# Residual and output products accumulated in the token bank, with scores and transposes moved into the value banks

## The edit

The four token banks `tok_ps` now hold a group's tokens from its token product to its join. The residual is written back into the token bank (for all groups but the last), the output products of these seven groups are added onto it, and `join` adds the output bias, which comes as a new 128 x 128 input. The bias product of these groups is gone. Scores use the value bank `kv_ps[0]`, and both kinds of transposes (of the normalised tokens, and of the second normalisation) use `kv_ps[1]`, with new waits between the users. For this the transposes and their two readers (`high_part` on ScalarE, `low_bits` on VectorE) move forward in the step, and the maximum of the last layer's weight, taken in the first steps before, moves to step 2.

```diff
-        h_ps, tr_ps, ring, kv_ps, so_ps = (bank[0], bank[4]), bank[1], bank[2:4], bank[5:7], bank[7]
-        ffn_ps = (*ring, *kv_ps, *h_ps, tr_ps, so_ps)
+        tok_ps, ring, kv_ps = (bank[0], bank[4], bank[1], bank[7]), bank[2:4], bank[5:7]
+        ffn_ps = (ring[1], tok_ps[2], *kv_ps, tok_ps[0], tok_ps[3], tok_ps[1], ring[0])
...
-            return kv_ps[1] if g.n == 2 else h_ps[g.par] if g.n < 2 else h_ps[(g.n + 1) % 2]
+            return tok_ps[g.n % 4]
 
         def scores_bank(g):
 
-
-            return h_ps[g.n % 2] if g.late() else so_ps
-
-        def swapped_bank(g):
-
-            return kv_ps[0] if g.first() else scores_bank(g)
+            return tok_ps[0] if g.last() else kv_ps[0]
 
         def out_bank(j):
 
-            return (so_ps, h_ps[0], h_ps[1])[j]
+            return (ring[0], tok_ps[0], tok_ps[3])[j]
 
         def yT_bank(g):
 
-            return so_ps if g.last() else tr_ps
+            return ring[0] if g.last() else kv_ps[1] if g.n < G - 3 else tok_ps[1]
...
+            sp.dma_start(obias[:, :], o_rows).then_inc(obias_in, 16)
+            sp.dma_start(wffn[:, :], ffn_w).then_inc(ffnw_in, 16)
...
-                    if g.late():
-                        pe.wait_ge(res_ready, min(g.n + 2, G))
+                    if g.last():
+                        pe.wait_ge(swp_silu, 2)
                     else:
-                        wait(pe, h2_ready, g.n)
+                        wait(pe, prod_ready, 2 * g.n - 1)
+                    if g.n == WEIGHT_STEP + 1:
+                        pe.wait_ge(wmax_read, 1)
...
-                    if (g + 3).there():
-                        wait(pe, low_ready, g.n + 4)
+                    if g.last():
+                        pe.wait_ge(h2_ready, G)
+                    elif g.n < G - 3:
+                        wait(pe, low_ready, min(g.n + 4, G))
                     else:
-                        wait(pe, low_ready, G)
-                        if g.last():
-                            pe.wait_ge(h2_ready, G)
-                        else:
-                            wait(pe, yT_ready, g.n)
+                        pe.wait_ge(h2_ready, G - 2)
+                        wait(pe, yT_ready, g.n)
...
-                        pe.wait_ge(wuvl_ready, 3)
+                        pe.wait_ge(wuvl_ready, 1)
...
-                    if g.n in (3, 4):
-                        before = {3: 0, 4: 1}[g.n]
-                        pe.wait_ge(xn_ready, before + 1)
-                        pe.wait_ge(res_ready, before + 1)
+                    if g.n == 3:
+                        pe.wait_ge(wuvl_ready, 3)
                     else:
-                        wait(pe, res_ready, g.n - 1 if g.n > 4 else 0)
+                        wait(pe, h2_ready, g.n - 3)
...
+            def transpose_tokens(g):
+                if g.there():
+                    wait(pe, xn_ready, g.n + 1)
+                    wait(pe, yT_ready, g.n - 3)
+                    for j, t0 in enumerate(TILE):
+                        last = nc.tensor.transpose(kv_ps[1][:, t0:t0 + 128], xn[g.par][:, j, :], ident)
+                    last.then_inc(xt_ready, 1)
...
+                        if half == 1:
+                            transpose_tokens(k + 2)
...
-                if isinstance(k.n, int) and k.n == -1:
-                    pe.wait_ge(wmax_part, 1)
-                    pe.wait_ge(swp_silu, 1)
-                    spread(kv_ps[0], wmag).then_inc(wmax_all, 1)
...
-                        if g.first() and c == 1:
-                            pe.wait_ge(xn_ready, 3)
-                            pe.wait_ge(res_ready, 3)
+                        if c == 1:
+                            wait(pe, low_ready, min(g.n + 3, G))
+                            wait(pe, yT_ready, min(g.n - 1, G - 3))
...
+                    if not g.first():
+                        pe.wait_ge(wuvl_ready, 3)
...
+                if k.n == WEIGHT_STEP:
+                    pe.wait_ge(wmax_part, 1)
+                    pe.wait_ge(prod_ready, 2 * k.n + 1)
+                    spread(kv_ps[0], wmag).then_inc(wmax_all, 1)
...
-                    to = so_ps[:, 0:NT * D].rearrange("p (j d) -> p j d", j=NT)
-                    mm(to, ones2[:, :], row2[:, R_OB:R_OB + D].unsqueeze(1).to_broadcast([128, NT, D]),
-                       start=True, stop=False)
+
+                    pe.wait_ge(res_ready, g.n + 1)
+                    ps = tokens_bank(g)
                     for c in range(2):
                         wait(pe, prod_ready, 2 * g.n + c + 1)
                         for j, t0 in enumerate(TILE):
-                            last = mm(so_ps[:, j * D:(j + 1) * D], prod[g.par][:, c, t0:t0 + 128], wo[:, c, :],
-                                      start=False, stop=(j == NT - 1 and c == 1))
+                            last = mm(ps[:, j * D:(j + 1) * D], prod[g.par][:, c, t0:t0 + 128], wo[:, c, :],
+                                      start=False, stop=(j == NT - 1 and c == 1), skip_group_check=True)
...
-                    pe.wait_ge(h2_ready, G - 2)
+                    pe.wait_ge(h2_ready, G - 1)
...
+            def residual_home(g, j):
+
+                return h2[:, (g.n * NT + j) * D:(g.n * NT + j + 1) * D] if g.last() else tokens_bank(g)[:, j * D:(j + 1) * D]
...
-                        last = run(h2[:, bass.ds(g.n * (NT * D) + j * D, D)], tokens_bank(g)[:, j * D:(j + 1) * D],
+                        last = run(residual_home(g, j), tokens_bank(g)[:, j * D:(j + 1) * D],
...
+                g = k + 2
+                if g.there() and not g.first():
+                    high_part(g)
...
-                    v.tensor_tensor(h2[:, bass.ts(g.n, NT * D)], so_ps[:, 0:NT * D], h2[:, bass.ts(g.n, NT * D)],
-                                    ALU.add).then_inc(h2_ready, 1)
+                    if g.n == 0:
+                        dve.wait_ge(obias_in, 16)
+                    v.tensor_tensor(h2[:, bass.ts(g.n, NT * D)].rearrange("p (j d) -> p j d", j=NT),
+                                    tokens_bank(g)[:, 0:NT * D].rearrange("p (j d) -> p j d", j=NT),
+                                    obias[:, :].unsqueeze(1).to_broadcast([128, NT, D]), ALU.add).then_inc(h2_ready, 1)
...
-                    last = v.tensor_scalar(h2[:, (g.n * NT + j) * D:(g.n * NT + j + 1) * D], tokens_bank(g)[:, j * D:(j + 1) * D],
+                    last = v.tensor_scalar(tokens_bank(g)[:, j * D:(j + 1) * D], tokens_bank(g)[:, j * D:(j + 1) * D],
...
-                weight_maximum()
...
+                rotate_rest(g)
                 low_weights(2)
-                rotate_rest(g)
-                weight_largest()
...
+                low_bits(k + 2)
+                if k.n == WEIGHT_STEP:
+                    weight_maximum()
...
-                low_bits(k + 2)
+                if k.n == WEIGHT_STEP:
+                    weight_largest()
                 rotate_rest(k + 1)
```

More of the change, by code:

```diff
@@ L53, with build @@
 K_ID, K_COS, K_SIN, NCONST = 0, D, D + S, D + 2 * S
-def build(nc, patches, tok_w, uv_t, o_t, ffn_w, cols, rows, bias_t, consts, out):
+def build(nc, patches, tok_w, uv_t, o_t, ffn_w, cols, rows, bias_t, consts, o_rows, out):
     ctx = ExitStack()
@@ L78, in build @@
         biasT = sb("biasT", [S, S])
+        obias = sb("obias", [128, D])
         rowf = sb("rowf", [1, NROW])
@@ L150, in build @@
         tokw_in, uv_in, wo_in, ffnw_in = sems("tokw_in", "uv_in", "wo_in", "ffnw_in")
-        row_in, col_in, con_in, bias_in = sems(
-            "row_in", "col_in", "con_in", "bias_in")
+        row_in, col_in, con_in, bias_in, obias_in = sems(
+            "row_in", "col_in", "con_in", "bias_in", "obias_in")
         swapped = sems("swapped0", "swapped1")
@@ L158, in build @@
             "tokb_ready", "rows_ready", "wuvh_ready", "wuvl_ready", "wswp_ready")
-        wmax_part, wmax_all, wexp_ready, wq_ready = sems("wmax_part", "wmax_all", "wexp_ready", "wq_ready")
+        wmax_part, wmax_all, wmax_read, wexp_ready, wq_ready = sems("wmax_part", "wmax_all", "wmax_read", "wexp_ready", "wq_ready")
         h_ready, xt_ready, ring_ready, qk_ready, kv_ready, o_ready, yt_ready, swp_ready = sems(
@@ L224, in build @@
         FIRST, LOOP_TO = -3, 5
+        WEIGHT_STEP = 2
         def steps(eng, step, to=G):
@@ L233, in centred_ps @@
         def centred_ps(i):
-            return (ring[1], kv_ps[0], so_ps)[i][:, 0:UV_PART[i][1] - UV_PART[i][0]]
+            return (ring[1], kv_ps[0], tok_ps[3])[i][:, 0:UV_PART[i][1] - UV_PART[i][0]]
         def weights(g):
@@ L294, in _ @@
             load_x(Group(0, 2))
-            sp.dma_start(wffn[:, :], ffn_w).then_inc(ffnw_in, 16)
             load_x(Group(0, 3))
@@ L413, in part @@
                               start=False, stop=(c == 1))
-                pe.wait_ge(h2_ready, g.n)
+                pe.wait_ge(silu_done, 5 * G)
                 pe.wait_ge(kern_ready, G)
@@ L472, in step @@
                         pe.wait_ge(wswp_ready, 2)
-                        pe.wait_ge(res_ready, g.n)
```

(45 more changed lines are left out.)

## The computation

```python
h = einsum('bnk,kd->bnd', patches(x), W) + b                    # 32 x 92 x 128
y = layernorm(h)
xn = y / max(norm(y) * 128**-0.5, 1e-5) * ln_g
u, v, base = split(silu(xn @ uv_w.T + uv_b), (256, 256, 128))
q, k = rope(base * gamma[0] + beta[0]), rope(base * gamma[1] + beta[1])
kern = square(relu((q @ k.T + w_bias[idx]) / sqrt(128)))        # 92 x 92 a sequence
h = h + y + (u * (kern @ v)) @ o_w.T + o_b                      # residual h + y, output product, o_b
y2 = layernorm(h)
h = h + fp8(y2 * 448 / max|y2|) @ fp8(weight * 448 / max|weight|) * scales
```

## Where the time went without the edit

| | before |
|---|---|
| median of three runs | 101.25 us (101.24 to 101.42) |
| the profiled execution | 101.74 us |
| its span in the profile | 99.9 us |
| TensorE (PE) busy | 89.1 us, 89%, 663 matmuls |
| VectorE (DVE) busy | 82.6 us, 83% |
| ScalarE (ACT) busy | 63.6 us, 64% |
| GpSimd (POOL) busy | 52.5 us, 53% |
| granted TensorE clock | 1.00 |

### Its profile

The page is one execution under the profiler, slowest core; times in us unless marked ns, Lnnn a source line. Parts: engine busy times, 40 slices in busy tenths (PEclk is TensorE's granted clock), DMA queues, the critical chain, the costliest instruction groups (busy, mean ns, idle before and its releaser), DMA issues. The chain is left out here.

```text
span 99.9 us, 2060 instructions
## 1 busy us (share of the span) xinstructions
PE 89.1 (89%) x663; PEld 80.2 (80%) x663; DVE 82.6 (83%) x282; ACT 63.6 (64%) x148; POOL 52.5 (53%) x62
## 2 busy tenths in 40 slices
PE   5982999799899999999999999899899999949950
PEld 2571898689799999999999999799799985628830
DVE  5699989699986986999698699489999987799930
ACT  3725878584384788499399758966836115897630
POOL 1587593308069838938975993891729154000000
PEclk9999999999999999999999999999999999999999
DMA  2970000041041005004201100300000000002694
GB/s 56 331 231 2 0 0 3 0 99 58 0 97 54 3 12 144 2 0 87 70 3 37 42 0 0 75 7 0 0 0 0 0 7 3 0 0 57 180 261 105
DMA packets 6332, 5.06 MB, mean 51 GB/s; under 512 B 817, under 2 KB 6193, under 8 KB 6322
## 3 DMA queue, kind: packets, MB, share of 16 engines
q1 hardware_dynamic: 5904, 4.74, 17.6%
q10 hardware_dynamic: 418, 0.20, 0.8%
HBM read 2.30 MB, written 1.51 MB: 38 GB/s over the span
## 5 line engine op out<-in xcount | busy, mean ns | idle before, releaser
L537 PE MATMUL bank<-kern,vv 92*128 92x92 f32 x128 | 15.6, 275 | 0.9 <-ACT kern L656 0.9
L537 PEld LDWEIGHTS bank<-kern,vv 92*128 92x128 f32 x128 | 14.9, 192 | 1.5 <-issue 1.5
L809 POOL TENSOR_TENSOR pcos<-base,con 128x368 f32<-128x368 f32 x8 | 7.8, 972 | 14.3 <-ACT base L635 14.3
L837 POOL TENSOR_SCALAR yn<-h,mv,rr 128x128 f32<-128x128 f32 x18 | 14.1, 798 | 1.0 <-POOL rr L827 1.0
L962 DVE SCALAR_TENSOR_TENSOR prod<-bank,uT 128x368 f32<-128x368 f32 x16 | 8.5, 534 | 5.2 <-PE bank L537 5.2
L635 ACT ACTIVATE uT<-bank 128x368 f32<-128x368 f32 x14 | 6.4, 475 | 9.2 <-PE bank L341 9.1
L827 POOL TENSOR_TENSOR rr<-powin,expo 128x3 f32<-128x3 f32 x8 | 7.2, 899 | 7.9 <-DVE powin L1009 7.9
L854 POOL TENSOR_TENSOR rr<-powin,expo 128x6 f32<-128x6 f32 x7 | 9.4, 1337 | 2.2 <-DVE powin L1099 2.2
L566 PE MATMUL bank<-wo,prod 128*128 128x128 f32 x84 | 10.5, 274 | 0.0
L566 PEld LDWEIGHTS bank<-wo,prod 128*128 128x128 f32 x84 | 10.4, 191 | 0.0
L635 ACT ACTIVATE vv<-bank 92x512 f32<-92x512 f32 x16 | 9.1, 588 | 0.9 <-PE bank L341 0.7
(11 more groups left out here) (156 smaller groups left out, 243.2 us busy)
## 6 DMA issues: line engine op xcount, KB each, us to landing
xT<-patches SPq DMA_DIRECT2D x8, 184.0 KB, 2.9
bswp<-base SPq DMA_DIRECT2D x12, 92.0 KB, 2.2
out<-h SPq DMA_DIRECT2D x7, 128.0 KB, 1.9
wuv<-uv_t SPq DMA_DIRECT2D x1, 320.0 KB, 3.2
out<-h SPq DMA_DIRECT2D x1, 224.0 KB, 2.6
out<-h SPq DMA_DIRECT2D x2, 112.0 KB, 2.6
con<-consts SPq DMA_DIRECT2D x1, 156.0 KB, 3.6
wo<-o_t SPq DMA_DIRECT2D x1, 128.0 KB, 3.1
```

The source lines that it names most:

```text
L537: last = mm(per_batch(kv_ps[c], b), vv[g.par][:, b, c * 128:(c + 1) * 128], per_batch(kern[g.par], b), start=True, stop=True)
L837: last = nc.gpsimd.tensor_scalar(yn[g.par][:, j, :], h2[:, (g.n * NT + j) * D:(g.n * NT + j + 1) * D], mv2[g.par][:, j, 0:1], rr2[g.par][: ...
```

## Expected

The prediction took TensorE to bound the middle, and chains over all engines the end. Gains of 2.0 us less 0.3 us for new waits gave 101.25 - 2.0 + 0.3 = 99.6 us, range 98.5 to 100.9 us.

## Measured

Run time went up by 1.7%.

| | before | after |
|---|---|---|
| median of four executions each | 101.33 us (101.24 to 101.42) | 102.88 us (102.51 to 103.9) |
| ratio to before | | 1.0169, 95% interval 1.0093 to 1.0245 |
| the profiled execution | 101.74 us | 102.51 us |
| its span | 99.9 us | 100.7 us |
| start of the first join | 26.42 us | 29.10 us |

What follows compares the result with a forecast made beforehand.

Steps and rivals of the forecast that it cites:

- The start gains 0.4 us.: Start: shorter waits of the first base product (0.5 us) and first rotation (0.2 us), overlapping in part, together gain 0.4 us.
- The low bits should just fit, 0.3 us for steps in which they don't.: Value product's second half: waits for low bits read from its bank; slack a few tenths, so 0.3 us loss allowed.
- The rival that the prediction named: Shared value bank: low bits 0.5 us late in six steps lose 3.0 us, giving 102.3 us; chance of slower 0.08.
- Seven bias products are worth 1.3 us, the scores' wait 0.3 us.: Middle: seven removed bias products at 0.18 us gain 1.3 us; scores no longer waiting for the join gain 0.3 us.
- The start-to-start distance is a bias product's price.: Output products: each removed bias product gains 0.18 us, its distance to the next start, not its 0.34 us length.
- The residual in PSUM is free.: Residual write and join: writing to PSUM instead of SBUF, with the join reading one operand of each, costs nothing.

Runs made afterwards that it cites:

- both moves: Changed kernel with the third weights' part rounded and split earlier and group 2's low bits moved ahead in step 0: 99.48 us, ratio to before 0.9813.

## Looking back

### Why the prediction was wrong

The prediction was 99.6 us, in a range of 98.5 to 100.9 us and with 0.87 for faster. The measured time was 102.88 us, 1.7% above the kernel before.

**The main cause.** Two new waits of TensorE at the start, 2.1 and 1.2 us long, put the first join 2.68 us later than before the change (29.10 against 26.42 us). The first is a bank that found a new user: the last of the three parts of the centred weights lies in bank 7, which now takes the fourth group's tokens, and VectorE splits off that part's low half only at 18.50 us, behind the last part of a rotation that the change moved ahead of it. The second is the value product of step 0, which shares its bank with the transposed tokens and waits until VectorE has read their low bits, late in that step. With the third part made earlier alone, the maximum over all tokens came 1.81 us earlier; with the low bits moved up alone, 0.99 us earlier; with both, 2.91 us earlier, and the kernel took 99.48 us (0.9813 of before, 0.9765 to 0.9862). Nothing else of the change was undone for that.

**"The start gains 0.4 us."** This step failed: the start lost 2.68 us. The prediction counted the waits that the change takes away at the start: the base product no longer needs all three parts of the low weights, and the rotation ends sooner. Both are true, and with the two waits cured the first join starts 0.24 us earlier than before (26.18 us). But the need for the third part wasn't removed. It moved to the token product, which stands in TensorE's order ahead of that base product, and the rotation ahead of `low_weights(2)` made it later. With only VectorE's order put back the wait was 1.1 us in place of 2.1: the new place of the tokens is one half of it, and the order the other. The diff shows the new wait for `wuvl_ready` at 3; the prediction priced the wait that went away from that semaphore and not the one that came.

**"The low bits should just fit, 0.3 us for steps in which they don't."** Right for the middle and wrong for step 0. In a middle step they end at 58.24 us and the value products, started at 57.57 us, run without a gap. In step 0 VectorE also carries an early residual of 1.04 us, which the middle steps don't have, and a short instruction ahead of the low bits took 0.72 us beside GpSimd's sine product, where it takes 0.17 us without it. The wait was 1.2 us, and 0.99 us came back when the low bits were moved up in that step alone, against the 0.3 us set aside. The slack was read from one middle step and taken for all of them. The rival that the prediction named, low bits 0.5 us late in each of six steps and 102.3 us in all, is not what happened, though its time is near the measured one: they were late in one step.

**"Seven bias products are worth 1.3 us, the scores' wait 0.3 us."** The middle did give 1.40 us, near that part of the sum (51.83 us from first join to last before, 50.42 us after). But the prices were attributed wrongly. With the bias product gone and the scores waiting for the join again (and the two waits at the start cured), the way was 51.85 us: no gain. In three of the four steps with that wait the step took 8.52 to 8.56 us, as before the change, so there the missing product brought nothing; it brought 0.17 and 0.18 us in the last two steps, whose scores wait for no join. With the bias product put back and the scores free, the way was 51.25 us: 0.58 us gained. Only both give 1.4 us. The prediction read the middle as bound by TensorE alone, as its busy time filled the 10 us window. By the timelines a ring through VectorE and GpSimd filled the 8.53 us from join to join as well, and the scores' wait for the join was a link of it. The small idle time ahead of the scores, 0.3 us in all on TensorE, was no measure of what that link cost. That this ring bounds the step is read from the timelines and borne out by the run with the wait put back; no link on GpSimd was shortened to test it.

**A term put at nothing.** The change moves the maximum of the last layer's weight from the first steps to step 2, and the prediction has no term for it. The step from the second join to the third took 8.57 us after the change, beside 8.10 and 8.11 us of its neighbours, where the kernel before took 8.52 to 8.54 us in all three. So about 0.45 us of the middle's gain was lost in the step that took up the maximum. This is read from the steps; no run moved the maximum back.

**"The start-to-start distance is a bias product's price."** Its slot, 0.17 to 0.18 us, was about right where TensorE binds: putting the product back, with the scores free, cost nothing in one of six steps and 0.14 to 0.20 us in each of the other five, 0.82 us in all. The Trainium skill, "TensorE: Matmul & The Clock Gate", section "Back-to-back issue gap", puts the distance between the starts of isolated matmuls near N / 2.4 + 2.5 ns at the full clock, from which 0.16 us is an estimate for 384 columns. The 0.17 to 0.18 us that the timelines show are near it.

**"The residual in PSUM is free."** Right, as far as durations show it. ScalarE's write of one tile of the residual took 459 ns into SBUF and 432 ns into the bank, the join 553 and 549 ns, an output product 274 and 275 ns. The Trainium skill, "PSUM — Partial Sum Buffer", section "The four PSUM rules", says that writes of VectorE and ScalarE leave the bits that choose between adding and overwriting as they are, so that a product without a start adds onto their data wherever a product has set them before. Here the token products have written all the columns that the output products add to. That rule is about values, and these durations show no cost of it.

### What to carry to other kernels

When banks, buffers or semaphores are dealt out anew, list for each one its last user of the start-up before its first user of the steady pipeline, and price the added waits at the start from the start's own timeline: engines work in order there with other work than in the middle. A semaphore wait that leaves one instruction may have moved to an earlier one. A full TensorE is not proof that it alone bounds a loop: follow the step around once, from a join to the next, and see whether another ring takes just as long, before single prices are added up.

### What the runs showed of the hardware

**The granted clock.** The kernels with longer waits of TensorE at the start showed a lower clock more often. Each execution's mean granted TensorE clock was either 0.99 and more or 0.975 to 0.983:

| kernel | TensorE's waits, 10 to 30 us | executions at 0.983 or less | their times | times of the others |
|---|---|---|---|---|
| before | 0.5, 0.3, 0.2, 0.2 us | 4 of 36 | 101.83 to 102.0 us | 101.06 to 102.18 us |
| after | 2.1, 1.2, 0.3 us | 3 of 4 | 102.68 to 103.9 us | 102.51 us |
| third part earlier | 1.2, 0.2 us | 6 of 10 | 101.6 to 102.61 us | 100.14 to 101.09 us |
| low bits first | 2.1, 0.3 us | 7 of 10 | 102.08 to 103.67 us | 101.51 to 101.66 us |
| order put back | 1.1, 0.6, 0.3 us | 2 of 10 | 102.9 to 103.03 us | 100.92 to 101.78 us |
| both moves | 0.2 us | 0 of 4 | | 99.23 to 100.15 us |
| both moves, bias product back | 0.2 us | 0 of 4 | | 100.19 to 100.6 us |
| both moves, scores wait for the join | 0.2, 0.2 us | 0 of 8 | | 100.65 to 101.3 us |

Of the changed kernel's 1.5 us over the kernel before, 1.2 us stand in its one execution at full clock (102.51 against 101.33 us), the start's loss less the middle's gain; the rest comes with the lower clock of the other three. The Trainium skill, "TensorE: Matmul & The Clock Gate", section "What's actually happening", says that the slow clock (1.2 in place of 2.4 GHz) is the default and activity lifts it, and the direction of these counts agrees. All profiles shown are of executions at 0.994 or more, so where in the span the clock fell isn't seen. That the waits cause it is not shown; the counts only fit it.

**A short VectorE instruction beside a GpSimd product.** In step 0 `powin`, 128 x 3 elements, took 0.59 to 0.83 us in the six profiled executions in which GpSimd's sine product ran beside it, and 0.17 us in the two in which it did not. Where the sine product started with a rotation of VectorE instead (the kernel with the low bits first), that rotation took 1.36 us and not 0.59 us. The score sum and `prod`, which read PSUM, took their 0.54 us beside GpSimd's products too (in the changed kernel at 55.21 and 59.68 us). What the two engines share is not tested here.
